# Shared up products among the gating steps, wide one-hot tables, down sums between two ups, an output stage on pairs of tiles

## The chip, the core and the metric

The kernel runs on one core of one Trainium2 chip, in one launch. The metric is the device time of that core in microseconds. TensorE (PE) multiplies matrices, VectorE (DVE), ScalarE (ACT) and GpSimd (POOL) work on tiles of up to 128 partitions, and SyncE (SP) issues transfers; ScalarE and GpSimd issue transfers too. The engines run at the same time and wait for each other by semaphores.

## The reference

A Macaron block on x of 4 x 1024 tokens with 256 features, in float32:

```
x = x + 0.5 * FFN(LN(x));  x = x + Attention(LN(x));  x = x + 0.5 * FFN(LN(x))

FFN:  scores = sigmoid(x @ gate.T)              # 8 experts
      w, idx = top_k(scores, 2);  w = 2.5 * w / sum(w)
      shared = (silu(x @ Wg.T) * (x @ Wu.T)) @ Wd.T          # 352 wide
      routed = sum over the 2 picked experts of w * expert(x) # 176 wide each
Attention: 16 heads of 16, causal softmax, output projection with bias
```

Both FFNs use the same weights. The normalised tokens are sent only to the two experts that each has picked.

## The kernel before

x stays in on-chip memory as 32 tiles of 128 tokens (`X`). A float32 product is done as three passes of a faster format: each operand is split in a high part (a copy in that format, on ScalarE) and a low part (what is left, subtracted on VectorE or GpSimd), and TensorE adds high x high, high x low and low x high (`split_passes`).

Each feed-forward has three stages. `front_stage` (L125) normalises all tokens, scores them for the experts, prepares the experts' weights, sorts the picks into blocks of one expert each, and makes the list of tokens per block (`tok_u`). `expert_stage` gathers these tokens and runs the experts, and isn't changed. `combine_stage` (L941) does the shared units for 24 of the 32 tiles and adds the routed rows, gathered back. Between the two feed-forwards stands the attention: `project_stage` (L1239), `softmax_stage` (L1474), `output_stage` (L1873).

**Front.** Eight gating steps q handle four tiles (512 tokens) each. In a step VectorE normalises the tiles of step q+2 into one of two buffers (`normalise`, L467), TensorE transposes those of step q (`transpose_x`, L641), ScalarE rounds them (`x_high`, L352) and VectorE subtracts (`x_low`, L473); ScalarE issues the store of the normalised rows (`keep_xn`, L358), which must have landed before `normalise` of step q+2 may overwrite the buffer; TensorE computes the scores (`logits`, L652) and turns them (L661). Windows 0 and 1, eight tiles, come last (`GATED`), since their transposed values must live on: they get their shared units here. ScalarE rounds an expert's weights in four instructions (`expert_high`, L394 and L396) and GpSimd subtracts (`expert_low`, L324). After the sigmoid (L415) VectorE runs a chain of small operations, each waiting for the one before (`find`, `choose`, `weigh`, `place`, `slots`, `divide`, L511 to L572). Among these stand the shared units of windows 0 and 1: six `up` products (L675), each followed by `silu` (ScalarE, L373), `gated_h` (VectorE, L481), `h_high` (ScalarE, L387) and a subtraction (GpSimd L330, or VectorE `h_low_2`, L488), then `down` and `add_shared` (L494). Last, `one_hot` makes for each of 64 groups of 128 picks two tables (`TSEL` L588, `RSEL` L590) of one VectorE instruction each, which TensorE multiplies (`tokens`, L706) to get the token list.

**Combine.** Six windows w of four tiles. TensorE does `up(w,0)`, the transposes of window w+1, `down(w-1)`, `up(w,1)`, `up(w,2)`. `down(w-1)` waits for the last `h_low` of window w-1, which VectorE makes after `gated_h` (L1072) and ScalarE's `h_high` (L1040). VectorE also adds the routed rows (`add_routed`, L1108) and the shared sums (`add_shared`, L1093).

**Output.** SP loads the output weights and bias, then the rows of x saved in `x_scratch`; GpSimd adds the bias to them (L1926). For each of 32 tiles ScalarE copies the attention's rows, TensorE transposes, ScalarE and VectorE split, TensorE multiplies, VectorE adds to the rows (L1977) and takes statistics (L1965).

## Time and profile before

| | us |
|---|---|
| median of 3 runs (1397.09, 1402.78, 1401.51) | 1401.51 |
| profiled execution, its own time | 1398.17 |
| span of the profiled execution | 1396.5 |
| first feed-forward: loading, front, experts, combine | to 18.5, 131, 286, 401 |
| attention: project, softmax, output | to 503, 968.5, 1020 |
| second feed-forward: front, experts, combine | to 1131, 1287, 1396.5 |
| mean granted clock of TensorE, as a share of full speed | 0.92 |

Over the span TensorE is busy 85%, VectorE 72%, ScalarE 55%, GpSimd 38%. In a timeline a row has the start and length in us, the engine, the line, what is written from what, the shapes and the count; the bracket at its end is how long the engine sat idle before and which engine's instruction it waited for.

### The profile page before, as it was taken

How to read it: one execution, taken by the hardware profiler on the slowest of the kernel's cores; microseconds unless marked ns; L12 is line 12 of the kernel's file. 1: busy time of each engine (PE TensorE's matmuls, PEld its weight loads, DVE VectorE, ACT ScalarE, POOL GpSimd, SP SyncE). 2: the span in 40 equal slices, each digit the busy share in tenths (PEclk: the TensorE clock that was granted, in tenths of full speed). 3: DMA queues.
4: the chain of work that ended last, by engine and by line, in shares of the span. 5: the costliest groups of instructions: out<-in, count | busy, mean ns of one | idle time of the engine just before them, and what ended most of it. 6: DMA issues, size and time to landing. Idle time of an engine off the chain costs nothing. (4 is left out here: it accounts for less than half of the span.)

```text
span 1396.5 us, 39221 instructions
## 1 busy us (share of the span) xinstructions
PE 1183.4 (85%) x13796; PEld 880.3 (63%) x13796; DVE 1010.5 (72%) x2409; ACT 766.3 (55%) x1845; POOL 529.7 (38%) x738
## 2 busy tenths in 40 slices
PE   1864999988849969999998999997858559998896
PEld 1643999967738825555554555543745549998775
DVE  6587666647768878988987888871785966664576
ACT  1640666653226616777776777876536226665521
POOL 0551444345524512323322233232515334442565
PEclk9785999989969979999999999999878869999899
DMA  5510444422255651222221222101235014443344
GB/s 180 179 38 16 126 131 133 122 74 82 80 175 171 221 108 45 68 60 57 68 60 50 60 61 64 38 4 57 76 98 163 16 56 132 131 132 99 106 126 127
DMA packets 96404, 132.45 MB, mean 95 GB/s; under 512 B 15660, under 2 KB 81132, under 8 KB 96236
## 3 DMA queue, kind: packets, MB, share of 16 engines
q1 hardware_dynamic: 74732, 86.07, 20.3%
q0 software_dynamic: 13056, 35.67, 9.1%
q10 hardware_dynamic: 8448, 8.39, 1.8%
q8 instruction: 116, 1.90, 0.6%
q14 instruction: 52, 0.43, 0.1%
HBM read 81.35 MB, written 48.23 MB: 93 GB/s over the span
## 5 line engine op out<-in xcount | busy, mean ns | idle before, releaser
L1705 ACT ACTIVATE s_PR<-s_ps_b 128x512 f32<-128x512 f32 (+3 forms) x768 | 331.2, 496 | 122.6 <-PE s_ps_b L1816 117.9
L1725 DVE TENSOR_REDUCE s_MX<-s_ps_a 128x1 f32<-128x512 f32 (+3 forms) x608 | 357.9, 654 | 49.8 <-PE s_ps_a L1794 47.0
L1816 PE MATMUL s_ps_b<-QO,KO 99*32 99x512 bf16 (+3 forms) x3072 | 216.9, 329 | 7.4 <-issue 3.7
L1681 POOL TENSOR_SCALAR_AFFINE_SELECT s_PR<-s_PR 128x256 f32<-128x256 f32 x256 | 103.0, 405 | 305.7 <-ACT s_PR L1705 299.8
L1794 PE MATMUL s_ps_a<-KO,QO 96*32 96x512 bf16 (+3 forms) x3072 | 211.7, 337 | 1.5 <-DVE s_MX L1725 1.2
L786 POOL DMA_INDIRECT f_XG<-xn_scratch,f_tok_u x144 | 136.0, 945 | 200.3 <-PE f_ps_x L882 138.6
L997 POOL DMA_INDIRECT f_YG<-y_scratch,f_slots_u x128 | 125.4, 980 | 113.4 <-DVE X L1108 48.6
L1833 PE MATMUL s_ps_o<-s_PR,s_VG 128*17 128x512 f32 (+3 forms) x1536 | 158.8, 488 | 1.0 <-POOL s_PR L1681 0.6
L892 PE MATMUL f_ps_u<-f_W,f_xh 128*128 x576 | 153.8, 349 | 0.0
L1816 PEld LDWEIGHTS s_ps_b<-QO,KO 99*32 99x32 bf16 x3072 | 81.4, 96 | 90.0 <-ACT s_PR L1705 43.2
L1794 PEld LDWEIGHTS s_ps_a<-KO,QO 96*32 96x32 bf16 x3072 | 80.9, 99 | 68.7 <-DVE s_MX L1725 25.0
L914 PE MATMUL f_ps_y<-f_W,f_hh 112*128 (+1 forms) x576 | 121.1, 303 | 1.0 <-DVE f_hh L846 0.7
L1789 PE MATMUL s_ps_a<-s_neg,s_identb 128*32 128x128 bf16 (+2 forms) x1408 | 92.7, 252 | 9.9 <-POOL s_identb L1646 9.3
L839 DVE TENSOR_TENSOR f_xl<-f_ps_x,f_xh 128x256 fp32r<-128x256 f32 x144 | 61.1, 425 | 52.0 <-ACT f_xh L811 48.7
L892 PEld LDWEIGHTS f_ps_u<-f_W,f_xh 128*128 128x128 f32 x576 | 95.5, 193 | 0.2 <-issue 0.2
L892 PE MATMUL f_ps_u<-f_W,f_xl 128*128 x288 | 94.7, 329 | 0.0
L811 ACT ACTIVATE f_xh<-f_ps_x 128x256 fp32r<-128x256 f32 x144 | 54.8, 380 | 72.1 <-PE f_ps_x L882 71.8
L858 DVE TENSOR_TENSOR f_H<-f_SG,f_ps_u 128x176 f32<-128x176 f32 x144 | 48.6, 338 | 58.7 <-issue 49.7
L914 PEld LDWEIGHTS f_ps_y<-f_W,f_hh 112*128 112x128 f32 (+1 forms) x576 | 87.9, 190 | 2.3 <-issue 2.2
L826 ACT ACTIVATE f_SG<-f_ps_u 128x176 f32<-128x176 f32 x144 | 45.8, 318 | 70.3 <-issue 57.6
L805 ACT ACTIVATE f_YS<-f_ps_y 128x256 f32<-128x256 f32 x144 | 55.3, 384 | 37.8 <-PE f_ps_y L914 37.8
L1040 ACT ACTIVATE f_hh<-f_H 128x512 fp32r<-128x512 f32 (+1 forms) x36 | 22.7, 631 | 90.3 <-PE f_ps_y L1189 36.9
(217 smaller groups left out, 2691.2 us busy)
## 6 DMA issues: line engine op xcount, KB each, us to landing
y_scratch<-f_YS SPq DMA_DIRECT2D x144, 128.0 KB
qk_scratch<-p_QK SPq DMA_DIRECT2D x32, 384.0 KB, 3.1
QO<-qk_scratch SPq DMA_DIRECT2D x96, 128.0 KB, 2.8
KO<-qk_scratch SPq DMA_DIRECT2D x96, 128.0 KB, 2.7
xn_scratch<-f_XN ACTq DMA_DIRECT2D x16, 512.0 KB, 2.9
f_RAW<-in_w_up SPq DMA_DIRECT2D x16, 352.0 KB, 3.1
X<-in_x SPq DMA_DIRECT2D x4, 1024.0 KB, 9.2
x_scratch<-X SPq DMA_DIRECT2D x1, 4096.0 KB
```

The lines of the kernel that those rows point to most:

```text
L786: nc.gpsimd.indirect_dma_start(out=XG[:, j % 4, :], out_offset=None, in_=xn_dram[:, :], in_offset=bass.IndirectOffsetOnAxis(ap=tok_u[:, j: ...
L839: nc.vector.tensor_tensor(xs[1][:, k % 2, :], ps_x[k % 2][:, 0:D], xs[0][:, k % 2, :].bitcast(F32), ALU.subtract).then_inc(xl_done, 1)
L892: last = nc.tensor.matmul(ps_u[k % 2][:, 0:2 * FF], xs[a][:, k % 2, c * P:(c + 1) * P], W_at[:, ds(offset + ((S.UL if b else S.UH) + c * 2 ...
L914: last = nc.tensor.matmul(ps_y[b][:, 0:D], h, W_at[0:h.shape[0], ds(offset + at, D)], start=i == 0, stop=i == len(plan) - 1)
L997: nc.gpsimd.indirect_dma_start(out=YG[:, t % RING, c, :], out_offset=None, in_=y_dram[:, :], in_offset=bass.IndirectOffsetOnAxis(ap=slots_ ...
L1681: nc.gpsimd.affine_select(out=tile, in_=tile, compare_op=ALU.is_ge, fill=0.0, base=0, pattern=[[0, 2], [1, P]], channel_multiplier=-1)\
L1705: nc.scalar.activation(PR[:, u // 2 % SLOTS, u % 2, 0:W - lo], ps_b[u % RING][:, lo:W], ACT.Exp, scale=SCALE).then_inc(exp_done, 1)
L1725: nc.vector.tensor_reduce(MX[:, h:h + heads, i, s], ps_a[slot][:, 0:heads * keys].rearrange("p (h n) -> p h n", h=heads), AX.X, ALU.max).t ...
L1789: nc.tensor.matmul(scores[strip, :, keys - P:keys], identb[:, strip], neg[:, 0:heads, :], start=True, stop=False, skip_group_check=True)
L1794: last = nc.tensor.matmul(ps_a[slot][strip, at:at + keys], QO[k][0:R, h, i * P + strip.start:i * P + strip.stop], KO[k][0:R, h, s * W:s * ...
L1816: last = nc.tensor.matmul(ps_b[u % RING][strip, lo:W], KO[k][0:RM, h, i * P + strip.start:i * P + strip.stop], QO[k][0:RM, h, hf * W + lo: ...
L1833: last = nc.tensor.matmul(ps_o[32 * h:32 * h + V1, lo:W], VG[k][:, i, h * V1:(h + 1) * V1], PR[:, (2 * n + h // 2) % SLOTS, h % 2, 0:W - l ...
```

## The change

- Front: the gating steps go in the order of the windows, 0 first. The six `up` products of windows 0 and 1 stand in steps 2 to 7, one each, with their silu, `gated_h`, `h_high` and subtractions. Their transposed tiles stay in the space of experts 6 and 7; later steps use a buffer of their own, `XT`. The shared weights have a raw buffer of their own (`RAWS`), so the loads of experts 0 and 1 no longer wait for the shared weights' subtraction. Temporaries of the selection lie in buffers that are free by then, so the chain after the sigmoid waits for their last readers.
- Tables: for eight groups together, one VectorE comparison of 8 x 72 and one of 8 x 128 columns, with operands repeated by a step of 0; ScalarE multiplies each of the eight by the token's number (`token_ids`).
- Combine: `down(w-1)` stands between `up(w,1)` and `up(w,2)`; the split h has a buffer for each of two windows; `add_shared(w-1)` moves behind `h_low(w,1)`.
- Attention: output weights and bias are loaded and split in `project_stage`; the rows of the first eight tiles are loaded, and the bias added to them, in the last groups of `softmax_stage`. `output_stage` works on 16 pairs of tiles, with a whole bank of 512 columns for each.

```diff
-    GATED = tuple(range(NF, NW)) + tuple(range(NF))
+        RAWS = sb("RAWS", [P, 4 * HF + HC * D])
+        XT = sb("XT", [P, 2, 2 * 2 * 4 * P], F32R)
...
             def load_expert(n):
                 e, b = n, n % 2
-                if n == 0:
-                    sp.wait_ge(shared_lo, 2 + HC)
...
-            for n in range(XBLOCK - 1):
-                expert_low(n)
+            expert_low(0)
             h_low(0, 0)
+            expert_low(1)
             h_low(0, 1)
-            expert_low(XBLOCK - 1)
+            expert_low(2)
+            expert_low(3)
             h_low(1, 0)
+            expert_low(4)
             h_low(1, 1)
-            for n in range(XBLOCK, E):
+            for n in range(5, E):
                 expert_low(n)
...
+            def token_ids(n):
+                act.wait_ge(onehot, n + 1)
+                if n >= 2:
+                    act.wait_ge(tok_done, n - 1)
+                for g in range(CH):
+                    last = nc.scalar.activation(TSEL[:, n % 2, g, :], EQT[:, n % 2, g, :], ACT.Copy,
+                                                scale=id_f[:, n * CH + g:n * CH + g + 1])
+                last.then_inc(ids, 1)
             for q in range(NW):
+                if q >= 3:
+                    h_high(*divmod(q - 3, HC))
                 x_high(q, 0)
                 x_high(q, 1)
                 keep_xn(q)
                 if q >= 1:
                     copy_logits(q - 1)
-                if q == 2:
+                if q == 1:
...
-                if q >= 4:
-                    expert_high(q - 4)
+                if q >= 2:
+                    expert_high(q - 2)
+                    silu(*divmod(q - 2, HC))
+            h_high(NF - 1, HC - 1)
             copy_logits(NW - 1)
             act.wait_ge(gate_done, NW)
+            act.wait_ge(shared_lo, 2 + HC)
             nc.scalar.activation(SC[:, :, :].rearrange("p t e -> p (t e)"), ps_gate[:, 0:E * NT],
                                  ACT.Sigmoid).then_inc(sig_done, 1)
-            silu(0, 0)
-            expert_high(4)
-            h_high(0, 0)
...
+            for n in range(NW - 2, E):
+                expert_high(n)
             act.wait_ge(pre_done, 1)
...
+            for n in range(8):
+                token_ids(n)
...
             def one_hot(n):
                 if n >= 2:
                     dve.wait_ge(tok_done, n - 1)
-                for g in range(CH):
-                    at = n * CH + g
-                    nc.vector.tensor_scalar(TSEL[:, n % 2, g, :], row_h[:, 0:NJ], TF[:, at:at + 1], id_f[:, at:at + 1],
-                                            ALU.is_equal, ALU.mult)
-                    last = nc.vector.tensor_scalar(RSEL[:, n % 2, g, :], row_h[:, :], RF[:, at:at + 1], None,
-                                                   ALU.is_equal)
-                last.then_inc(rows, 1)
+                part = slice(n * CH, (n + 1) * CH)
+                nc.vector.tensor_tensor(EQT[:, n % 2, :, :], row_h[:, 0:NJ].unsqueeze(1).to_broadcast([P, CH, NJ]),
+                                        TF[:, part].unsqueeze(2).to_broadcast([P, CH, NJ]),
+                                        ALU.is_equal).then_inc(onehot, 1)
+                nc.vector.tensor_tensor(RSEL[:, n % 2, :, :], row_h[:, :].unsqueeze(1).to_broadcast([P, CH, P]),
+                                        RF[:, part].unsqueeze(2).to_broadcast([P, CH, P]),
+                                        ALU.is_equal).then_inc(rows, 1)
...
                 x_low(q, 1)
                 if q + 2 < NW:
                     normalise(q + 2)
+                if q == 5:
+                    h_low_2(0)
+                if q >= 2:
+                    gated_h(*divmod(q - 2, HC))
+            h_low_2(1)
             dve.wait_ge(sig_done, 1)
+            dve.wait_ge(hl_pool, 2 * NF)
+            for k in range(2):
+                dve.wait_ge(xn_out[k], 16 * (NW // 2))
             find(0)
             choose(0)
-            gated_h(0, 0)
             find(1)
-            gated_h(0, 1)
             choose(1)
...
+            for n in range(8):
                 one_hot(n)
+                if n == 1:
+                    add_shared(2)
+                if n == 3:
+                    add_shared(3)
+            units()
...
                 if q >= 2:
                     turn_logits(q - 2)
+                if q == 2:
+                    pe.wait_ge(shared_lo, 2)
+                if q >= 2:
+                    up(*divmod(q - 2, HC))
...
-            up(0, 0)
-            up(0, 1)
-            up(0, 2)
+            down(0)
             counts()
-            up(1, 0)
-            down(0)
-            up(1, 1)
-            up(1, 2)
-            tokens(0)
             down(1)
-            for n in range(1, 8):
+            for n in range(8):
                 tokens(n)
...
                 if w >= 1:
                     add_routed()
-                    add_shared(w - 1)
...
                 h_low(w, 1)
                 add_routed()
+                if w >= 1:
+                    add_shared(w - 1)
...
                 up(w, 0)
                 if w + 1 < NW:
                     transpose_window(w + 1)
+                up(w, 1)
                 if w >= 1:
                     down(w - 1)
-                up(w, 1)
                 up(w, 2)
...
+            sp.dma_start(WOR[:, :, :], w_out.rearrange("(c p) f -> p c f", p=P)).then_inc(out_in, 16)
+            sp.dma_start(BO[:, :], b_out.rearrange("(a f) -> a f", a=1).to_broadcast([P, D])).then_inc(out_in, 16)
...
+                if n == 6:
+                    pool.wait_ge(out_hi, 1)
+                    nc.gpsimd.tensor_tensor(WO[1][:, :, :], WOR[:, :, :], WO[0][:, :, :].bitcast(F32),
+                                            ALU.subtract).then_inc(out_lo, 1)
...
+                if isinstance(w, int) and w == 1:
+                    act.wait_ge(out_in, 32)
+                    nc.scalar.activation(WO[0][:, :, :], WOR[:, :, :], ACT.Copy).then_inc(out_hi, 1)
...
+                    if g == NG - 3 and n == 0:
+                        sp.dma_start(X0[:, :, :], x_dram[0:FIRST_ROWS * P, :].rearrange("(t p) d -> p t d", p=P)
+                                     ).then_inc(rows_in, 16)
...
+                    if n == 3 and g == NG - 2:
+                        pool.wait_ge(rows_in, 16)
+                        nc.gpsimd.tensor_tensor(X0[:, :, :], X0[:, :, :],
+                                                BO[:, :].unsqueeze(1).to_broadcast([P, FIRST_ROWS, D]),
+                                                ALU.add).then_inc(biased, 1)
...
-            for t, k in steps(dve, NT, 4):
-                if until(t, 1, NT):
-                    x_low(t + 1, (k + 1) % 4)
...
+            for p in range(NP):
+                k = p % 4
+                if p + 1 < NP:
+                    x_low(p + 1, (k + 1) % 4)
+                at = 2 * p - FIRST_ROWS
+                rows = X0[:, 2 * p:2 * p + 2, :] if at < 0 else XI[:, at:at + 2, :]
+                dve.wait_ge(y_done, p + 1)
+                if at >= 0:
+                    dve.wait_ge(biased, at // 4 + 1)
+                if p >= 1:
+                    dve.wait_ge(x_done, p)
+                nc.vector.tensor_tensor(X[:, 2 * p:2 * p + 2, :], ps_y[k][:, :].rearrange("p (i d) -> p i d", i=2),
+                                        rows, ALU.add).then_inc(x_done, 1)
+                if p >= 1:
+                    statistics(p - 1)
```

## Rows read from the trace of the kernel before

**Rows 1.** Stages by window: busy us (instructions) of PE, PEld, DVE, ACT, POOL; clock, DMA share.
```profile
68.00:131.00 63.00, 35.02 (x210) 28.74 (x208) 56.73 (x182) 15.67 (x31) 17.49 (x16) 0.74 0.09 27
287.00:401.00 114.00, 92.14 (x480) 76.73 (x480) 78.53 (x156) 39.22 (x72) 61.76 (x64) 0.89 0.25 75
...
1020.00:1068.70 48.70, 30.29 (x161) 21.99 (x162) 31.25 (x93) 25.72 (x49) 19.39 (x23) 0.77 0.53 165
...
1288.00:1396.50 108.50, 88.18 (x480) 73.46 (x480) 67.47 (x124) 39.48 (x72) 63.66 (x64) 0.93 0.40 117
```

**Rows 2.** The normalised tiles XN: time from the issue of a store to its landing.
```profile
DMA to landing us min/median/max: 2.9/2.9/6.5
```

**Rows 3.** Timeline of the first front: VectorE, GpSimd and ScalarE.
```profile
44.50 1.37 DVE L467 TENSOR_SCALAR f_XN<-X,MV,f_RSTD 128x256 f32<-128x256 f32 x4
...
54.44 3.19 POOL L324 TENSOR_TENSOR f_W<-f_RAW,f_W 128x704 fp32r<-128x704 f32 x3 [1.52 <-ACT f_W L394]
55.23 2.87 DVE L467 TENSOR_SCALAR f_XN<-X,MV,f_RSTD 128x256 f32<-128x256 f32 x4
...
68.01 0.42 DVE L511 TENSOR_REDUCE f_M<-f_SC 128x32 f32<-128x256 f32 x1 [5.35 <-ACT f_SC L415]
68.47 0.42 DVE L512 TENSOR_TENSOR f_EQ<-f_SC,f_M 128x256 f32<-128x256 f32 x1
...
74.16 2.30 DVE L512 TENSOR_TENSOR f_EQ<-f_SC,f_M 128x256 f32<-128x256 f32 x1
...
130.44 0.22 DVE L631 TENSOR_SCALAR f_tok_u<-f_ps_gate 128x72 uint32<-128x72 f32 x1
...
139.77 0.32 ACT L826 ACTIVATE f_SG<-f_ps_u 128x176 f32<-128x176 f32 x1 [1.52 <-issue]
```

**Rows 4.** VectorE's groups by shape, to 140 us: busy us, mean ns, idle.
```profile
L590 DVE TENSOR_SCALAR f_RSEL<-f_row_h,f_RF 128x128 f16<-128x128 f16 x64 | 16.1, 252 | 0.0
...
L526 DVE TENSOR_TENSOR f_SEL<-f_OH 128x256 bf16<-128x256 f32 x1 | 2.3, 2312 | 0.0
...
L578 DVE TENSOR_TENSOR f_GE<-f_row_f,f_CT 128x576 f32<-128x576 f32 x1 | 0.7, 749 | 0.0
```

**Rows 5.** ScalarE's groups by shape, whole span; same columns.
```profile
L1017 ACT ACTIVATE f_XN<-X,f_OFF,f_RSTD 128x256 f32<-128x256 f32 x48 | 24.8, 589 | 5.9 <-PEq L65 5.9
...
L1934 ACT ACTIVATE o_AT<-X 128x256 f32 x24 | 9.9, 412 | 0.1
...
L415 ACT ACT_TABLE_LOAD x2 | 2.6, 1283 | 0.0
...
L346 ACT ACTIVATE f_RSTD<-f_RSTD 128x32 f32<-128x32 f32 x2 | 0.5, 229 | 6.8 <-DVE f_RSTD L457 6.8
```

**Rows 6.** The chain of work that ended last, second combine: start, us, what.
```profile
1299.56 8.33 PE f_ps_u L1175 x36
1307.88 0.87 PE f_ps_x L1162 x8
...
1309.20 4.57 PE f_ps_y L1189 x36
...
1324.00 0.64 ACT f_hh L1040
...
1325.41 6.06 PE f_ps_y L1189 x36
```

**Rows 7.** VectorE's timeline, first combine.
```profile
319.91 0.69 DVE L1072 TENSOR_TENSOR f_H<-f_H,f_ps_u 128x512 f32<-128x512 f32 x1 [2.59 <-PE f_ps_u L1175]
...
336.47 0.69 DVE L1072 TENSOR_TENSOR f_H<-f_H,f_ps_u 128x512 f32<-128x512 f32 x1 [1.94 <-PE f_ps_u L1175]
```

**Rows 8.** Timeline of the output stage, VectorE and GpSimd.
```profile
974.35 0.43 DVE L1954 CAST o_Wh<-o_WR 128x512 fp32r<-128x512 f32 x1 [6.11 <-DMA o_BO<-in_b_out]
...
976.94 18.74 POOL L1926 TENSOR_TENSOR o_XI<-o_XI,o_BO 128x1024 f32<-128x1024 f32 x8 [11.38 <-DMA o_XI<-x_scratch]
...
1019.01 0.74 DVE L1965 BATCH_NORM_STATS2 ST<-X 128x6 f32<-128x256 f32 x2
```

More of the change, by code:

```diff
@@ L685, in down @@
                         pe.wait_ge(x_done, 2 * w + pair - 1)
-                    elif pair == 1:
-                        pe.wait_ge(pre_copied, 2)
                     for i in range(2):
@@ L1942, in _, with fix_rows @@
-            for t in range(3):
-                fix_rows(t, t)
-            x_high(0, 0)
-            for t, k in steps(act, NT, 4):
-                if until(t, 3, NT):
-                    fix_rows(t + 3, (k + 3) % 4)
-                if until(t, 1, NT):
-                    x_high(t + 1, (k + 1) % 4)
+            def fix_rows(p, k):
+                if since(p, 4):
+                    act.wait_ge(xT_done, p - 3)
+                nc.scalar.activation(AT[:, k, :], X2[:, ds(p * (2 * D), 2 * D)], ACT.Copy).then_inc(row_ready, 1)
@@ new lines, in x_high @@
+            def x_high(p, k):
+                act.wait_ge(xT_done, p + 1)
+                if since(p, 4):
+                    act.wait_ge(y_done, p - 3)
+                nc.scalar.activation(xs[0][:, k, :, :], ps_x[k][:, :].rearrange("p (c n) -> p c n", c=2),
+                                     ACT.Copy).then_inc(xh_done, 1)
+            for p in range(3):
+                fix_rows(p, p)
+            x_high(0, 0)
+            for p, k in steps(act, NP, 4):
+                if until(p, 3, NP):
+                    fix_rows(p + 3, (k + 3) % 4)
+                if until(p, 1, NP):
+                    x_high(p + 1, (k + 1) % 4)
@@ L1980, in _, with x_low, statistics @@
-            dve.wait_ge(x_done, NT)
-            statistics(NT - 1)
+            def x_low(p, k):
+                dve.wait_ge(xh_done, p + 1)
+                nc.vector.tensor_tensor(xs[1][:, k, :, :], ps_x[k][:, :].rearrange("p (c n) -> p c n", c=2),
+                                        xs[0][:, k, :, :].bitcast(F32), ALU.subtract).then_inc(xl_done, 1)
+            def statistics(p):
+                for i in range(2):
+                    nc.vector.bn_stats(ST2[:, ds(12 * p + 6 * i, 6)], X2[:, ds(p * (2 * D) + i * D, D)]).then_inc(stats, 1)
```

237 lines of the change are left out of this document (96 added, 141 removed).

## The prediction, made before the result was known

> **What bounds the kernel now.** I read the engines' shares, then the work of each stage as windows of time, then within each changed stage the timeline or the chain of work, because no engine is the limit everywhere and a share over the span hides that. The span splits into the two feed-forwards (front 112 us, experts 153, combine 114 and 108.5) and the attention (project 102, softmax 465, output 51). Experts and softmax aren't touched. In the touched stages the reader should see who is nearly full [rows 1]. In the front's second half, between the sigmoid and the token list, VectorE works 56.7 of 63 us and TensorE waits for it. In the gating half nobody is full (TensorE 30 of 49, VectorE 31): a loop through a store sets the pace. In combine TensorE leads (92 of 114, 88 of 108.5), VectorE next (78.5, 67.5). The output stage starts late, on its weights [rows 8].
>
> The gating loop is this: normalise(q+2) overwrites the buffer of step q, so it waits until ScalarE's store of step q has landed. That takes 2.9 us at the median, 6.5 at worst [rows 2]. Today a step takes about 5 us, as normalise(q+2) and the issue of the next store are all else that lies in the loop.
>
> **Front, gating half.** The six shared ups move from behind the sigmoid into steps 2 to 7, and the loop grows. In the new order gated_h(q-2) stands behind normalise(q+2) on VectorE; ScalarE's h_high of it stands ahead of the two x_high of step q+1, and these ahead of the store of q+1. So one turn is: landing 2.9 [rows 2]; normalise, four instructions, 1.37 alone or 2.87 while GpSimd subtracts [rows 3], I take 2.9, since GpSimd now also does three h_low; gated_h 0.69 [rows 7]; h_high 0.64 [rows 6]; one x_high 0.6, the same kind of copy; handovers 0.3. Sum 8.0. TensorE's own work in a step is 8 transposes 0.87, 12 up matmuls at 8.33/36 each = 2.78 [rows 6], and logits about 1.4 at the same rate: 5.1, so it hides, as long as it is fast; the granted clock in this half was 0.77 [rows 1].
>
> Up to step 3 little changes: its store goes out near 46.9 us. Steps 4, 5 and 6 follow at 8.0, plus 0.7 for h_low_2: 71.6. Step 7 needs no normalise, 5.4 by TensorE's work and handovers: 77.0. The tail (last up 2.8, gated_h 0.7, h_high 0.6, logits copy and turn 1.6, table load 1.28 [rows 5], sigmoid 0.4) is 7.4: sigmoid done at 84.4. Today it is at 68.0 [rows 3]. Cost +16.4; in the second front (gating 48.7 us, [rows 1]) 65.9 against 48.7, +17.2. Bounds: turns of 6.5 (normalise at 1.37) give 78, landings of 6.5 each give 95.
>
> **Front, second half.** Today 62.7 us from 68.0 to 130.66 [rows 3]. After: find and choose, twelve operations at 0.42 long and 0.46 apart [rows 3], 5.5; the transposed sum 0.7; contention, since GpSimd still has three experts to subtract and an operation of 0.42 took 2.30 then [rows 3], 4.5; two add_shared at 0.65, 1.3; weigh, five short operations at 0.24, 1.2; place, five of 256 columns at 0.46 and six short ones at 0.2, 3.6 with a strided one; slots, four of 256 columns, two of them strided, 2.2; divide, six short ones, 1.4. Sum 20.4. The short ones are estimates from the 128x32 and 256-column rows. Gone are the four gated_h, the waits for ups and most of the handovers.
>
> The tables: today 64 pairs of small instructions; the 128-column one costs 252 ns [rows 4], a pair about 0.37 apart, 2.96 for a batch of eight. After, a batch has one VectorE comparison of 576 columns and one of 1024, and eight small ScalarE copies with the token's number as scale. VectorE: the nearest row is a wide comparison of 576 columns with a repeated operand, 749 ns [rows 4]; 0.6 without its overlap, 1.1 for 1024: 1.8 with gaps. ScalarE: 32 columns take 229 ns [rows 5], 72 then 263; two operands by pointer raise 256 columns from 412 to 589 [rows 5], so one adds 88; less the overlap of neighbours, 0.26 apart, 2.07 for eight. ScalarE paces it: first comparison 0.75 + 8 x 2.07 + last matmuls and tok_u 1.0 = 18.3. Together 38.7, or 23.9 us less than today. The expert loads that start earlier are behind nothing. The net is -7.5 in the first front and -6.7 in the second: **-14.2**. Bounds per front: +3.2 (landings 6.5) and -20.5 (turns 6.5, half the contention).
>
> One row speaks the other way: a two-operand instruction with 16-bit output and a strided view took 2312 ns for 256 columns [rows 4], partly GpSimd's doing. That is the upper bound of a comparison, a rival below; I stay near the 749, which has the same kind of repeated operand.
>
> A rule on this bears both ways. The Trainium skill (VectorE: DVE Perf Modes, "The perf-mode tier table (the rule you actually need)") lets an operation on two 16-bit tensors run at two elements a cycle; the microarchitecture page of the Trainium skill (Vector Engine (DVE) Microarchitecture Reference, 5.1) has it at one element when an operand repeats one element. By the first a batch on VectorE would be near 0.95, by the second 1.8; no row here shows a 16-bit two-tensor operation of this shape.
>
> **Table loads.** With silu ahead of the sigmoid the function table changes once more per feed-forward, 1.28 us each [rows 5]. The reload for the experts' silu stands in ScalarE's idle time ahead of it (1.52 us before the first of them, [rows 3]); cost 0, at most 1.3 each if that idle is gone. The Trainium skill (ScalarE: Activation LUTs, "What ACT_TABLE_LOAD costs") states 1283 ns, as the row has it, and about 1380 ns more to drain: by that the two would cost some 2.3 us in all, within the range.
>
> **Combine.** down(w-1) moves from ahead of up(w,1) to behind it, with h doubled by window so that the values aren't overwritten. Today it waits for the last h_low of the window before: the chain of the second combine goes from the ups through gated_h, h_high (1324.00, 0.64) and h_low to the down, which starts 0.77 after h_high's end, at 1325.41 [rows 6]. A period is 16.2 (1309.20 to 1325.41, [rows 6]), 16.6 in the first by the same step of VectorE (319.91 to 336.47, [rows 7]). TensorE needs 8.33 + 0.87 + 4.57 = 13.8 [rows 6]. VectorE needs 78.5/6 = 13.1 in the first, plus two waits of 0.64 for ScalarE = 14.4; 67.5/6 plus the same = 12.4 in the second [rows 1]. So the new periods lie about 0.4 above these, 14.8 and 14.5, as VectorE or TensorE is next and neither runs without gaps. Five of the six downs have such a wait: 5 x (16.6 - 14.8) = -9 and 5 x (16.2 - 14.5) = -8.5, **-17.5**. Bounds 0 (add_shared, now later, holds the routed sums up, and the wait only changes its name) to -14 and -12.
>
> **Output.** Today VectorE waits 6.11 us for the bias load before it rounds the weights (done 975.5), and the first add waits for GpSimd, which started at 976.94 after 11.38 idle [rows 8]. The end is 1019.75 [rows 8]. After, weights are rounded in the project stage and the first eight tiles have their bias. The first pair: copy 0.6, eight transposes, x_high 0.6, x_low 0.7, 12 matmuls: y near 974.7. Then 16 pairs; each costs VectorE 2 x 0.6 (512 columns) and two statistics at 0.33 = 1.87, TensorE 8 transposes and 12 matmuls 1.85; with handovers 2.1. GpSimd's six biases (2.34 each for four tiles, [rows 8]) take 2 pairs each, done ahead. End 974.7 + 33.7 = 1008.4: **-11**. Bounds -5.5 (a pair 2.5, twice a tile's pace of today) and -15.4 (1.85 each).
>
> **What moves into project and softmax.** The weight load and a rounding (ScalarE 0.64, GpSimd about 1.2) enter the project stage, whose pace TensorE sets; the load stands behind a 4 MB store on SP's queue, and is first needed a quarter of the stage later. If it landed late, ScalarE would wait with its x_high queued behind. The bias of eight tiles (2 x 2.34 = 4.7 us on GpSimd, [rows 8]) stands late in softmax between two masks. I take **+0.5**; 5 if the mask then comes late and probabilities wait.
>
> **Sum.** The profiled execution took 1398.2; 1398.2 - 14.2 - 17.5 - 11 + 0.5 = 1356.0. The median of the three runs shown is 3.3 higher; I add 1: **1357**.
>
> **Rivals.**
> B, the gating half is cheaper: turns of 6.5 and little contention, 13 less per front: 1331. For it: normalise alone takes 1.37. Against: GpSimd has work in each step.
> B2, one-hot tables faster than ScalarE's 2.07: if its scaled copies run 0.175 apart, the pointer costing nothing, 1.4 a batch, and VectorE needs half its 1.8, 8 x 0.67 = 5.4 less per front: 1346. The first of the two rules above would give VectorE's part of that. Against: the pointers in [rows 5] did cost.
> C, the stores land at 6.5 in each turn, as the slowest did [rows 2], with three more loads beside them: +10.6 per front: 1378.
> D, combine gains nothing: VectorE is the next limit, in both combines: 1374.5.
> E, slower: the wide comparisons cost what the 2312 ns row hints. Without GpSimd's wait some 1.1 us for 256, 4.4 ns a column, 7.0 us a batch for 1600 columns in place of 2.07: +39 per front: 1435. It decides from a batch of 5.1 us (3.2 ns a column) on. Against: 749 for 576 is 1.3.
> F, the change does nothing in sum: C and D together, 1395.
>
> **How the numbers follow.** Forecast, A, 0.52 (its own range 1343 to 1372, each term half way to its bounds), B 0.15, B2 0.05, C 0.13, D 0.10, E 0.03, F 0.02. The range 1331 to 1380 takes in B to C; what lies outside is E, F, half of B below 1331 and a quarter of C above 1380, 0.05 + 0.08 + 0.03 = 0.16. Faster by over 0.5%, which is about what a measurement of this kernel can tell: A to D with B2, 0.95, less 0.01 for what no case names, 0.94; within 0.5%, F and that 0.01, 0.03; slower, E, 0.03.
>
> **What would show it.** Stores of XN 8 us apart in the gating half (6.5 or 11.7 speak for B or C); the first sigmoid's end near 84; tok_u some 7 us earlier than its 130.66; a batch of tables of 2.1 us, paced by ScalarE's copies; in combine the down's wait for h_low gone and a period near 14.4; the first y of output near 6 us after the stage's start and pairs 2.1 apart. Wrong would make it: a slow comparison; a gating loop paced by TensorE at a lower granted clock; a down that now waits for add_shared; or a transfer at the start of output that was hidden.

## The result

The changed kernel takes **1371.75 us** at the median of 10 runs (1363.14 to 1379.99); the kernel before takes 1400.59 (10 runs, 1395.32 to 1404.10). The ratio is **0.9796, with a 95% interval of 0.9767 to 0.9825**: 28.8 us faster. The forecast was 1357, a gain of 44; the result is inside the range of 1331 to 1380, and 15 us above its middle. Two terms of the sum were larger than forecast, and one, the largest, did not come at all.

The profiled execution took 1361.09 (span 1359.0). A second profile of the same kernel, taken in experiment 1, took 1381.34 (span 1379.3); there the kernel before was slower too, 1407.29 at the median. The spans are cut at the same marks in every profile (the statistics of a feed-forward, the token list `tok_u`, the first gather of `YG`, project's statistics, the first maximum of softmax, the first copy of output). Times in us:

| | span | front 1 | experts 1 | combine 1 | project | softmax | output | front 2 | experts 2 | combine 2 |
|---|---|---|---|---|---|---|---|---|---|---|
| before | 1396.5 | 107.7 | 157.8 | 115.4 | 98.0 | 467.3 | 56.3 | 105.4 | 158.3 | 107.4 |
| changed | 1359.0 | 97.0 | 158.3 | 111.2 | 98.6 | 468.1 | 41.0 | 97.0 | 158.4 | 106.4 |
| changed, second profile | 1379.3 | 97.3 | 158.6 | 120.9 | 98.7 | 468.6 | 40.8 | 97.0 | 158.3 | 116.0 |
| forecast of the difference | -42.2 | -7.5 | 0 | -9 | +0.5 with softmax | | -11 | -6.7 | 0 | -8.5 |

Read the two profiles of the changed kernel against each other first: every stage agrees within 0.5 us, but combine, which differs by 9.7 and 9.6. Without combine the two profiles are 32.3 and 31.3 us shorter than that of the kernel before. The median gain of 28.8 therefore leaves about 3 us that the two combines together have lost.

### The front after

Two stores of the normalised tiles, in the timeline of ScalarE's queue (start, length, engine, line; the one between them, at 60.10, follows below), and VectorE's normalise of one step with its wait:

```profile
52.99 0.37 ACTq L366 DMA_DIRECT2D xn_scratch<-f_XN  x1
...
68.09 0.37 ACTq L366 DMA_DIRECT2D xn_scratch<-f_XN  x1
```

```profile
56.97 2.33 DVE L476 TENSOR_SCALAR f_XN<-X,MV,f_RSTD 128x256 f32<-128x256 f32 x4 [1.72 <-DMA xn_scratch<-f_XN]
59.21 0.67 DVE L490 TENSOR_TENSOR f_H<-f_H,f_ps_u 96x512 f32<-96x512 f32 x1
...
81.15 0.42 DVE L520 TENSOR_REDUCE f_M<-f_RAWS 128x32 f32<-128x256 f32 x1 [1.49 <-ACT f_RAWS L436]
...
101.75 0.76 DVE L596 TENSOR_TENSOR f_LT<-f_row_h,f_TF 128x576 f16<-128x576 f16 x1
...
103.56 0.75 DVE L596 TENSOR_TENSOR f_LT<-f_row_h,f_TF 128x576 f16<-128x576 f16 x1
...
119.79 0.23 DVE L640 TENSOR_SCALAR f_tok_u<-f_ps_gate 128x72 uint32<-128x72 f32 x1 [0.41 <-PE f_ps_gate L715]
```

ScalarE behind that normalise:

```profile
59.92 0.63 ACT L393 ACTIVATE f_hh<-f_H 96x512 fp32r<-96x512 f32 x1 [2.69 <-DVE f_H L490]
60.10 0.37 ACTq L366 DMA_DIRECT2D xn_scratch<-f_XN  x1
60.46 1.06 ACT L361 ACTIVATE f_XT<-f_ps_x 128x512 fp32r<-128x512 f32 x2
```

The loop is the one forecast but for its last links: normalise waits for the landing of the store (1.72), and the stores are 7.11 and 7.99 apart, the latter in the step that has `h_low_2` as well. The store goes out 0.18 us after `h_high` has started, while `h_high` still runs and ahead of the `x_high` at 60.46; so these two are hardly in the loop. VectorE's first operation behind the sigmoid stands at 81.15, where it stood at 68.01 [rows 3]; from there to the end of `tok_u` it is 38.9 us in place of 62.7. The landings of the stores:

```profile
DMA to landing us min/median/max: 2.9/3.8/4.5
```

The tables, as groups by shape to 140 us (busy, mean ns, idle), against 16.1 us for the 64 narrow ones of one kind before [rows 4]:

```profile
L599 DVE TENSOR_TENSOR f_H<-f_row_h,f_RF 128x1024 f16<-128x1024 f16 x8 | 9.7, 1217 | 0.0
...
L596 DVE TENSOR_TENSOR f_LT<-f_row_h,f_TF 128x576 f16<-128x576 f16 x8 | 6.0, 752 | 0.1
```

```profile
L411 ACT ACTIVATE f_XN<-f_LT,f_id_f 128x72 f16<-128x72 f16 x64 | 16.0, 340 | 9.2 <-DVE f_LT L596 9.2
```

Windows of the front's gating half and of its second half (columns as in [rows 1], whose first row is the second half before):

```profile
18.50:81.00 62.50, 48.42 (x235) 35.14 (x236) 40.22 (x101) 36.30 (x70) 30.80 (x33) 0.94 0.49 149
...
81.00:120.00 39.00, 17.84 (x137) 15.84 (x136) 37.04 (x62) 20.30 (x75) 6.51 (x6) 0.68 0.03 10
```

VectorE is busy 37.0 of 39 us of the second half; it was 56.7 of 63 before. It still sets this half, with a third less to do.

### Combine after

The two combines as windows of the first profile of the changed kernel, against the second and fourth row of [rows 1]:

```profile
277.00:388.00 111.00, 91.09 (x480) 76.03 (x480) 78.52 (x167) 39.69 (x73) 64.09 (x65) 0.88 0.26 77
...
1251.00:1359.00 108.00, 90.25 (x480) 75.65 (x480) 66.91 (x124) 39.33 (x72) 64.04 (x64) 0.90 0.40 117
```

TensorE's waits in the first combine (line waiting and what for: total us, times, longest), of the kernel before, then of the first and of the second profile:

```profile
PE f_ps_y L1189 <- DVE f_hl L1079: 13.0, 5, 5.1
```

```profile
PE f_ps_u L1182 <- issue: 5.5, 4, 2.0
PE f_ps_y L1196 <- issue: 4.9, 1, 4.9
...
PE f_ps_u L1182 <- DVE f_H L1078: 2.1, 1, 2.1
```

```profile
PE f_ps_u L1182 <- ACT f_H L1038: 8.7, 3, 2.9
PE f_ps_y L1196 <- DVE f_hl L1085: 6.0, 1, 6.0
```

The down's five waits for `h_low` are one, at the last down, which nothing follows. In their place the *up* products (L1182) wait, five times in the first profile and six in the second: once at the stage's start (1.4), otherwise for a bank that silu or `gated_h` of the window before has not emptied. (The first profile puts most of these waits down to "issue"; they stand at the same place.) The work of VectorE is the same (78.5 us in the kernel before and in the first profile). None of its idle time in these first combines is put down to a gathered row, so the rows themselves were there in time.

### Output after

The first addition of the kernel before; then VectorE's first addition in the changed kernel, the last, and the statistics behind it:

```profile
979.42 0.42 DVE L1977 TENSOR_TENSOR X<-o_ps_y,o_XI 128x256 f32<-128x256 f32 x1 [3.25 <-POOL o_XI L1926]
```

```profile
961.79 0.69 DVE L2003 TENSOR_TENSOR X<-o_ps_y,X 128x512 f32<-128x512 f32 x1 [1.73 <-PE o_ps_y L2031]
...
990.09 0.69 DVE L2003 TENSOR_TENSOR X<-o_ps_y,o_XI 128x512 f32<-128x512 f32 x1 [0.52 <-PE o_ps_y L2031]
990.70 1.40 DVE L1989 BATCH_NORM_STATS2 ST<-X 128x6 f32<-128x256 f32 x4
```

The first addition comes 6.5 us after the stage's start at 955.3 (forecast 6.2), and the sixteen are (990.09 - 961.79)/15 = 1.89 apart, not 2.1. By its own ends the stage took 51.5 us before (968.23 to 1019.75, [rows 8]) and takes 36.8 now. Of these 14.7 us, 4.7 lie ahead of the first addition (11.2 us after the start before, 6.5 now) and 10.0 behind it.

### The profile page after: what moved, and what is told of

Same layout as the page of the kernel before. It is cut to its first block and busy times, and to the rows that moved or that the text cites. A ratio compares the mean times of both kernels' runs of the same rounds, so it can differ in the third digit from the quotient of the medians.

```text
span 1359.0 us, 38859 instructions
## 1 busy us (share of the span) xinstructions
PE 1174.7 (86%) x13796; PEld 874.2 (64%) x13796; DVE 984.1 (72%) x2151; ACT 794.3 (58%) x1944; POOL 535.3 (39%) x738
## 5 line engine op out<-in xcount | busy, mean ns | idle before, releaser
L1182 PE MATMUL f_ps_u<-f_xh,f_WUh 128*128 128x512 f32 (+1 forms) x144 | 61.3, 426 | 9.8 <-issue 6.9
L888 PE MATMUL f_ps_x<-ident,f_XG 128*128 128x128 f32 x288 | 56.6, 279 | 11.9 <-DMA f_XG<-xn_scratch,f_tok_u 11.9
```

Of the source, the lines that this page charges most:

```text
L1182: last = nc.tensor.matmul(ps_u[(2 * n + a) % 4][0:used, :], WU[b][:, c, a, at:at + used], xs[x][:, w % 2, c, :], start=i == 0, stop=i == 5)
```

## The experiments

What was to be explained: where the 17.5 us of combine went. One theory is that the new order only moves the wait. Between `up(w,2)` and `up(w+1,1)`, which needs its banks, stand `up(w+1,0)` and the transposes, 3.7 us of TensorE's work; before, the down stood there as well. By it the old order in the changed kernel would be a few us slower, and spreading the down over both places would win. The rival is that the order is not what sets the pace, and that something with a varying cost does. The other experiments take the remaining parts of the change one at a time. "The changed kernel" is the base of every diff. Experiments 1 to 4, 5 to 8 and 9 to 10 ran on one chip each, so times compare directly within such a group, and between groups by their ratio to the kernel before on the same chip.

**1. The changed kernel again**, on the chip of experiments 2 to 4.

> The changed kernel as it is, for a second profile. Theory A (the combine's moved down sums traded one wait for another, in every execution): the stages repeat within 2 us, combine at 106 to 109 us in both feed-forwards. Theory B (the new order is worth its 17 us, and the one profiled execution lost most of it to stalls that come and go): a combine falls to 102 or below in this profile, or differs by over 3 us from 108.2 and 106.4. The time should stand 28 us (24 to 33) under the kernel before.

Measured: 1382.55 us, ratio 0.9803 (0.9765 to 0.9840). The ratio repeats. The profile gave the third row of the table, with combine 9.7 and 9.6 us longer: A's repetition within 2 us did not come, and of B's two signs the spread did, but upward, and the fall to 102 did not. Four of its windows have a gap ahead of the second up, three of them of 2.9 us. TensorE's first up product after the wait, and ScalarE's silu that it waits for:

```profile
315.40 0.50 PE L1182 MATMUL f_ps_u<-f_xh,f_WUh 128*128 128x512 f32 x1 [2.94 <-ACT f_H L1038]
...
333.62 0.79 PE L1182 MATMUL f_ps_u<-f_xh,f_WUh 128*128 128x512 f32 x1 [2.88 <-ACT f_H L1038]
```

```profile
314.75 0.59 ACT L1038 ACTIVATE f_H<-f_ps_u 96x512 f32<-96x512 f32 x1 [6.85 <-remote]
...
332.97 0.59 ACT L1038 ACTIVATE f_H<-f_ps_u 96x512 f32<-96x512 f32 x1 [6.83 <-remote]
```

A window takes 18.2 us here (314.75 to 332.97), longer than the 16.2 to 16.6 before the change [rows 6, 7]. ScalarE is idle for 6.8 us ahead of that silu at 314.75, although the half of the third up that it reads is recorded as over at 307.3. What it waits for has no releaser in the profile ("remote"). The ends of matmuls are modelled in a profile, so it doesn't tell whether the product was late or only the word of it. Behind the gap TensorE is slower for a while. Windows of this profile, one ahead of the gap, one in it, two behind it:

```profile
304.00:311.00 7.00, 7.00 (x40) 5.75 (x39) 5.38 (x11) 2.04 (x4) 5.33 (x6) 1.00 0.31 94
311.50:315.40 3.90, 0.96 (x9) 0.64 (x7) 1.05 (x3) 0.59 (x1) 1.38 (x2) 1.00 0.32 92
316.00:319.80 3.80, 3.80 (x11) 2.99 (x10) 3.03 (x8) 2.08 (x4) 0.94 (x1) 0.55 0.00 0
319.80:326.00 6.20, 6.20 (x46) 5.59 (x45) 5.60 (x12) 1.61 (x3) 4.86 (x5) 1.00 0.38 108
```

The granted clock is 1.00, then 0.55 (most of it at the lower level, 1.2 GHz) behind the 3.9 us in which TensorE was busy for 0.96, and 1.00 again. So a gap costs its own length and, as an estimate from these windows, some 1.7 us more (3.8 x 0.45).

**2. The old order in combine** (`old_combine`), the rest as changed.

```diff
-        hs = [sb("hh", [P, 2, HC, 4 * P], F32R), sb("hl", [P, 2, HC, 4 * P], F32R)]
+        hs = [sb("hh", [P, HC, 4 * P], F32R), sb("hl", [P, HC, 4 * P], F32R)]
...
-                up(w, 1)
                 if w >= 1:
                     down(w - 1)
+                up(w, 1)
                 up(w, 2)
```

with `add_shared` where it stood before.

> The changed kernel with the combine stage of before (down sums ahead of the second up, one buffer for h). Theory A: the combine part of the change is worth 5 us in all (2 to 8), so this kernel is 5 us slower than the changed one. Theory B: it is worth 13 to 18 us, so this kernel is that much slower.

Measured: 1372.23 us, 0.9747 (0.9718 to 0.9776), 10 us below the changed kernel on the same chip, though the two intervals overlap a little. Combine took 117.2 and 109.4, between the changed kernel's two profiles. The new order is thus not worth 17.5 us with the gathers present, nor anything: if it moves the time, it is upward. Both expectations were for a slower kernel, so both failed, the first theory's too. Its profile has the old wait back:

```profile
PE f_ps_y L1195 <- DVE f_hl L1085: 14.1, 5, 5.1
```

**3. The down in halves** (`spread`): pair 0 of `down(w-1)` between `up(w,1)` and `up(w,2)`, pair 1 after `up(w,2)`; `add_shared` follows in halves.

```diff
                 if w >= 1:
-                    down(w - 1)
+                    down(w - 1, (0,))
                 up(w, 2)
+                if w >= 1:
+                    down(w - 1, (1,))
```

> The changed kernel with the down sums of a window split: the first pair of tiles stays between the second and the third up, the second pair goes behind the third up, and its shared sum is added behind the last h_low. Theory A: in the changed kernel only one up and the transposes (3.7 us of TensorE) lie between the third up of a window and the second of the next, which needs the same banks of PSUM and so waits for silu and the product; with half a down sum more between them (2.2 us) that wait goes, and periods fall from 16.3 to 14.5-15: 6 to 8 us less per combine, 12 to 16 in all. Theory B: no such wait sets the pace, 0 (within 3 us).

Measured: 1367.32 us, 0.9716 (0.9688 to 0.9744): 15 us below the changed kernel on the same chip, with intervals apart. Combine took 110.4 and 112.9 in its profile, within what the changed kernel's two profiles show. It has good windows, 13.8 us from one `gated_h` to the same of the next window (319.49 to 333.26) with no wait of `gated_h` between, and bad ones like this, in ScalarE's timeline:

```profile
317.38 0.60 ACT L1038 ACTIVATE f_H<-f_ps_u 128x512 f32<-128x512 f32 x1 [5.90 <-remote]
```

The gain fits the first theory's reason, more of TensorE's work between the release of a bank and its next use, but the interval overlaps that of the old order, and the same unexplained idle is there.

**4. `gated_h` ahead of normalise** (`gated_first`), which takes `gated_h` out of the gating loop behind the landing.

```diff
-                if q + 2 < NW:
-                    normalise(q + 2)
                 if q == 5:
                     h_low_2(0)
                 if q >= 2:
                     gated_h(*divmod(q - 2, HC))
+                if q + 2 < NW:
+                    normalise(q + 2)
```

> The changed kernel with VectorE's product of silu and up (gated_h) ahead of the normalise of step q+2 in each gating step. Theory A (the loop through the store, normalise, gated_h, h_high, x_high sets the step): normalise with its wait for the store leaves the loop of h, a step falls from 7.1 to about 5.5, four steps of each front, 5 us less per front, 9 in all (5 to 12). Theory B (TensorE or ScalarE sets the step, the wait for the store is covered): within 2 us.

Measured: 1366.61 us, 0.9698 (0.9656 to 0.9739). The fronts took 92.0 and 91.4 in place of 97.0 and 97.0. The stores and the sigmoid's end, in its timeline:

```profile
50.60 0.37 ACTq L366 DMA_DIRECT2D xn_scratch<-f_XN  x1
...
56.42 0.43 ACTq L366 DMA_DIRECT2D xn_scratch<-f_XN  x1
```

```profile
76.37 0.42 DVE L520 TENSOR_REDUCE f_M<-f_RAWS 128x32 f32<-128x256 f32 x1 [1.48 <-ACT f_RAWS L436]
```

The step is 5.8 us where it was 7.1, and the sigmoid comes 4.8 earlier. So the loop through landing, normalise, `gated_h` and store is what paced the gating half, and `gated_h` need not lie in it. In its gating half no wait of VectorE is put down to a landing any more; `gated_h` waits four times, 7.7 us in all, for its up product instead. The whole gained 15.9, more than the two fronts' 10.6; the rest is within what combine varies by.

**5. No gathers in combine** (`no_gather`). It leaves out the gathered rows: `YG` is zero, and a one-column fill by GpSimd stands for each gather.

```diff
-                    nc.gpsimd.indirect_dma_start(
-                        out=YG[:, t % RING, c, :], out_offset=None, in_=y_dram[:, :],
-                        in_offset=bass.IndirectOffsetOnAxis(ap=slots_u[:, c, t:t + 1], axis=0)
-                    ).then_inc(gathered[t % RING], 16)
+                    nc.gpsimd.memset(PAD[:, 2 * t + c:2 * t + c + 1], 0.0).then_inc(gathered[t % RING], 16)
```

> The changed kernel without the gathers of routed rows in both combine stages: the rows that VectorE adds are zeros written once, and GpSimd only signals (the output lacks the routed experts). Theory P (the gathers' transfers and the work of issuing them disturb TensorE or VectorE in some windows): both combine stages fall to 100 to 103 us, six periods of 13.8 and the ends, in every execution. Theory Q (the order on TensorE alone makes it late: the second up of a window waits for silu of the third up of the one before): a combine stays at 108 or above, and ScalarE's long idle ahead of the third silu stays.

Measured: 1338.16 us, 0.9544 (0.9508 to 0.9579), with runs from 1337.22 to 1340.28 only. Combine took 102.1 and 95.4. Its first combine, as a window and as TensorE's waits:

```profile
277.50:377.00 99.50, 87.51 (x480) 73.99 (x480) 76.89 (x156) 38.10 (x72) 5.82 (x65) 0.91 0.00 1
```

```profile
PE f_ps_y L1197 <- DVE f_hl L1086: 4.9, 1, 4.9
PE f_ps_x L1170 <- ACT f_XN L1024: 4.4, 1, 4.4
PE f_ps_u L1183 <- DVE f_xl L1071: 1.4, 1, 1.4
```

Only the waits at the stage's two ends are left. VectorE has as much to do as with gathers (76.9 us), and `gated_h` runs window after window at TensorE's own 13.8, as here:

```profile
305.75 0.67 DVE L1079 TENSOR_TENSOR f_H<-f_H,f_ps_u 128x512 f32<-128x512 f32 x1
...
319.52 0.67 DVE L1079 TENSOR_TENSOR f_H<-f_H,f_ps_u 128x512 f32<-128x512 f32 x1
```

So the gathers cost combine 9 to 19 us in the first and 11 to 21 in the second feed-forward. In the first combines of experiments 5, 9 and 10 no wait of ScalarE or VectorE is put down to "remote". With the gathers went most of the variation of this kernel; that all of it is theirs isn't shown, as experiment 6, with gathers, varies by 3.3 us and experiment 10, without, by 6.8.

**6. Both improvements** (`both`): experiments 3 and 4 together.

> Down sums split by pair, and gated_h ahead of normalise, together. If the two gains are of different stages they add: fronts 92 us each, combines as in the split kernel (110 to 113), 25 us under the changed kernel on the same chip, some 50 (3.6%) under the kernel before. If the step in the gating half only moves its wait, less than 20.

Measured: 1350.05 us, 0.9627 (0.9597 to 0.9657), the fastest of the kernels that compute everything, 1348.5 to 1351.8, and 54 us below the kernel before, where some 50 were expected. Fronts 92.2 and 91.6, combine 107.7 and 109.6.

**7. The narrow tables** (`narrow`): the 64 pairs of small comparisons of before, in the changed kernel; the two wide comparisons and ScalarE's copies go.

```diff
+                for g in range(CH):
+                    at = n * CH + g
+                    nc.vector.tensor_scalar(TSEL[:, n % 2, g, :], row_h[:, 0:NJ], TF[:, at:at + 1], id_f[:, at:at + 1],
+                                            ALU.is_equal, ALU.mult)
+                    last = nc.vector.tensor_scalar(RSEL[:, n % 2, g, :], row_h[:, :], RF[:, at:at + 1], None,
+                                                   ALU.is_equal)
```

> The changed kernel with the one-hot tables of before: 64 pairs of small VectorE instructions, no copies on ScalarE. A batch of eight then takes 2.96 us in place of 2.0: eight batches, 7 to 8 us more in each front (97 to 105), 15 in all. Rival: the chain is paced by something else (TensorE's table products, the units), then under 3 us per front.

Measured: 1387.69 us, 0.9883 (0.9843 to 0.9923). The fronts took 105.9 and 106.6, so the wide tables are worth 8.9 and 9.6 us of them, somewhat more than the 7 to 8 expected. What is left between this and before (107.7 and 105.4) is the rest of the front's change, the moved ups above all: -1.8 and +1.2, nothing in sum.

**8. Output weights loaded late** (`late_weights`): the load and both roundings go from project to the start of output; the rows with their bias stay early.

```diff
+            dve.wait_ge(weights_in, 16)
+            nc.vector.tensor_copy(WO[0][:, :, :], WR[:, :, :]).then_inc(weights, 1)
+            dve.wait_ge(weights, 1)
+            nc.vector.tensor_tensor(WO[1][:, :, :], WR[:, :, :], WO[0][:, :, :].bitcast(F32),
+                                    ALU.subtract).then_inc(weights, 1)
```

> The changed kernel with the output weights loaded and rounded at the start of the output stage again, on VectorE; bias, first rows and pairs as in the change. If the early weights are worth their share of the gain of 14.7 us: the output stage grows from 41 to 44 or 45 us (3 to 4 us, the weights being ready 7.3 us after its start in place of TensorE starting at 4). Rival: the load lands under the first transposes, below 1 us, and all of the gain is from pairs and the early bias.

Measured: 1370.46 us, 0.9781 (0.9742 to 0.9820). Output took 43.6 in place of 41.0: early weights are worth 2.6 us of the stage's 15, less than the 3 to 4 expected. Whole times cannot show it, as combine varies by more. Pairs and the early bias were not taken apart; the 10.0 us behind the first addition fall in the part that pairs pace.

```profile
958.67 0.43 DVE L1987 CAST WOh<-o_WR 128x512 fp32r<-128x512 f32 x1 [3.68 <-DMA o_WR<-in_w_out]
```

**9. Ordinary loads in place of gathers** (`plain_rows`), in the first combine only: SP loads as many rows of the same size in plain order, so the routed rows there are other tokens'; the second combine still gathers.

```diff
+                for t in range(NT):
+                    if t >= RING:
+                        sp.wait_ge(added, t - RING + 1)
+                    for c in range(TOP_K):
+                        at = (TOP_K * t + c) * P
+                        sp.dma_start(YG[:, t % RING, c, :], y_dram[at:at + P, :]).then_inc(gathered[t % RING], 16)
```

> The changed kernel where the first combine gets as many rows by ordinary loads from SP's queue in place of GpSimd's gathers (the same number and size, other rows, so the sums are wrong); the second combine is as changed. Theory P1 (GpSimd's work of issuing gathers is what makes TensorE late): the first combine falls to 100 to 103 us, as without gathers. Theory P2 (the transfers into on-chip memory do it, whoever issues them): it stays at 110 to 121, like the second one against its own 95.

Measured: 1352.95 us, 0.9667 (0.9630 to 0.9704). Its first combine as a window:

```profile
277.00:377.00 100.00, 86.86 (x480) 73.68 (x480) 76.93 (x156) 38.11 (x72) 0.00 (x0) 0.92 0.29 85
```

The first moves 85 GB/s, as much as the gathers did (77), and takes 101.6 us by the marks, as without any rows; GpSimd is idle in it. The second, with gathers, takes 106.6. The bytes are not what costs; that they come as gathers, issued by GpSimd, is. (The run changes the issuing engine and the scattered order of the rows together, and doesn't tell these apart.)

**10. The old order without gathers** (`no_gather_old`): experiments 2 and 5 together; it leaves out the gathered rows.

> The order of before in both combine stages (down sums ahead of the second up), the rest as changed, and no gathers. If the wait for h_low that the change takes away is real and only the gathers hide the gain: 7 to 9 us more in each combine than the changed order without gathers (102.1 and 95.4), so 109 to 111 and 102 to 104. If the order is worth nothing even undisturbed: within 2 us of them.

Measured: 1342.67 us, 0.9590 (0.9565 to 0.9616). Combine took 101.4 and 96.1, against 102.1 and 95.4 in the new order. TensorE's wait for `h_low`:

```profile
PE f_ps_y L1196 <- DVE f_hl L1086: 4.3, 3, 2.9
```

Of the five waits and 14.1 us of experiment 2, three and 4.3 us are left, 2.9 of them at the last down; so most of the wait went with the gathers. By these two profiles the order is worth nothing where they are absent, as TensorE's 13.8 us set the window with either. The times leave room: this profile is of the fastest of four executions (1338.2 to 1345.0), and the ratios of the two orders, 0.9590 and 0.9544, are some 6 us apart in favour of the new order, with intervals that just overlap. A gain of a few us without gathers is not ruled out; 7 to 9 in each combine fits neither profile.

## Why the prediction was right where it was, and where it failed

**Combine, -17.5: this step failed.** Measured: -4.2 and -1.0 in one profile, +5.5 and +8.6 in the other. The step read the wait for `h_low` in the chain [rows 6] as a product of the order, and took what TensorE and VectorE need by themselves (13.8 and 14.4) as the next limit. The limit was right: 13.8 is what a window takes without gathers. The cause was not. The wait came with the gathers, under which ScalarE and VectorE see a product late that is recorded as finished, and between windows it was nearly gone in the old order too when they were left out (1.4 us in experiment 10). The kernel before shows the lateness as well. TensorE's last matmul of the up product that the `gated_h` at 319.91 [rows 7] reads:

```profile
315.73 0.39 PE L1175 MATMUL f_ps_u<-f_xl,f_WUh 128*128 128x512 f32 x1
```

It is recorded as over at 316.1, 3.8 us before that `gated_h` starts. The silu that `gated_h` needs as well was over at 317.6, so 2.3 us are left in which all that it reads is recorded as done; the next down then waited 2.2 us for `h_low`. A change of order could only give it another place, and with less of TensorE's work between the release of a bank and its next use, the new place, `up(w+1,1)`, is no better, and by experiments 1 and 2 perhaps worse. The lower bound that the prediction gave, that the wait only changes its name, is what came, but at the up, for another reason than the `add_shared` named there. Rival D, combine gaining nothing, was right in its size and named VectorE as the cause, which experiment 5 rules out.

What stays open: why ScalarE and VectorE go on from TensorE's results up to 6.8 us late while GpSimd issues gathers, and why one profile has more and longer gaps (four windows, 2.9 us and more each) than the other (three, 1.9 to 2.3). Experiments 5, 9 and 10 show the gathers as the condition; neither the path by which they act has been shown, nor whether GpSimd's issuing or the scattered rows count. That it is the bytes in flight is ruled out by experiment 9.

**Gating half, +16.4: the loop right but for its last links, size 3.3 too large.** The sigmoid came 13.1 later, not 16.4. The steps are 7.1 rather than 8.0. Three terms were off: from a store's issue to the normalise behind its landing it took 4.0 (52.99 to 56.97) and not 2.9; normalise took 2.2 and not 2.9; and `h_high`, `x_high` and the handovers, 1.5 in the sum, cost only 0.2, since the store goes out 0.18 us after `h_high` starts. The last is the link that the prediction had wrong here, and the other two partly cancel. Experiment 4 shows the loop itself. Rival C is out, as no landing was over 4.5 where the slowest before was 6.5 [rows 2]; B's turn of 6.5 was not reached by this order of instructions, and a turn of 5.8 was by another.

**Second half, -23.9: right.** 38.9 us against 38.7, and by parts 20.6 up to the first comparison and 18.3 from there, against 20.4 and 18.3. A batch is paced by ScalarE's eight copies, 16.0/8 = 2.0 us against 2.07; VectorE's two comparisons, 1.8 us (101.75 to 103.56), are close behind. Experiment 7 shows that the tables carry about the front's whole gain. Front in sum: -10.7 and -8.4 by the marks, against -7.5 and -6.7.

The comparison of 1024 columns of two 16-bit operands took 1217 ns, 1.19 ns a column, and that of 576 took 752, as long as the 749 of the 32-bit one [rows 4]. Rival E, 4.4 ns a column, is out by the same row; with ScalarE at 2.0 a batch, B2 is out too. The Trainium skill (Vector Engine (DVE) Microarchitecture Reference, 5.1) has a two-source operation on 16-bit operands at one element a cycle where one of them repeats one element; the trace agrees with it, as 16 bits were no faster than 32. The Trainium skill (VectorE: DVE Perf Modes, "The perf-mode tier table (the rule you actually need)") has such operations on 16-bit tensors at two elements a cycle; by that 1024 columns would take, as an estimate, about half of 1217 ns, and this trace doesn't show it for these operands.

**Table loads, 0: right for the reload.** ScalarE's timeline, the load ahead of the first silu and the one ahead of the experts':

```profile
39.23 1.15 ACT L402 ACTIVATE f_W<-f_RAW 112x256 fp32r<-112x256 f32 x3
40.40 1.28 ACT L381 ACT_TABLE_LOAD   x1
41.81 0.60 ACT L381 ACTIVATE f_H<-f_ps_u 128x512 f32<-128x512 f32 x1
...
127.76 1.28 ACT L832 ACT_TABLE_LOAD   x1
129.19 0.32 ACT L832 ACTIVATE f_SG<-f_ps_u 128x176 f32<-128x176 f32 x1 [0.15 <-issue]
```

From `tok_u`'s end to the experts' first silu it is 9.2 us, against 9.1 before (130.66 to 139.77, [rows 3]): the reload is under other work. The load takes 1.28, and from the end of the activation ahead of it (40.38) to the start of the silu behind it, it is 1.43 in all. The Trainium skill (ScalarE: Activation LUTs, "What ACT_TABLE_LOAD costs") has 1283 ns for the load, which agrees, and about 1380 ns more for a drain, which the 1.43 leaves no room for; the measurement decides.

**Output, -11: 3.7 too small.** The start was right to 0.3. The pairs are 1.89 apart, where the prediction added up 1.85 for TensorE and 1.87 for VectorE and put 0.23 of handovers on top. These handovers don't show: both engines run nearly without a gap, as the window of the pairs has it (TensorE 27.7 of 28 us, VectorE 27.0). The 1.85 was made up of eight transposes and twelve matmuls; the trace has four and twelve to a pair, so the figure came out right with a wrong count.

```profile
962.00:990.00 28.00, 27.66 (x230) 26.93 (x228) 26.99 (x57) 12.97 (x23) 12.94 (x6) 1.00 0.18 61
```

Sixteen pairs at 0.2 less are 3.3 of the 3.7; the rest is the prediction's rounding of 11.35 to 11.

**Project and softmax, +0.5: +1.4** in the first profile (0.6 and 0.8), within what the stages differ by between runs (project 97.8 to 98.9 and softmax 467.0 to 469.2 over all experiments).

**The sum.** The parts other than combine gave 32.3 and 31.3 us in the two profiles where 24.7 was forecast, and combine cost some 3 us of the median where it was to give 17.5. The two misses pull opposite ways, and the range was wide enough to take in rival D. That the whole fell into it is luck as far as combine goes, the largest term.

## What to carry to other kernels

A wait that is to be removed has a cause of its own; before pricing its removal, ask what made the awaited value late, and look whether the stage's time repeats from run to run. If it doesn't, take the disturbing traffic away once (here by filling in place of gathers) and compare the two orders there: in this kernel these runs separated a difference of order, worth nothing by the profiles and a few us at most by the times, from a disturbance worth 9 to 21 us a stage. When a loop runs through the landing of a store, put behind the landing only what must be there: `gated_h` moved from behind `normalise` to ahead of it gave 5 us a front for no work at all.

## What was not expected of the hardware

- Gathers that GpSimd issues slow a stage that TensorE paces, though VectorE waited for none of their rows in the first combines. 64 of them (990 ns each on GpSimd, row below) cost 9 to 21 us of a combine of about 100, with VectorE's instructions of nearly unchanged length (`add_routed` 486 ns at the mean in the changed kernel and 480 in experiment 5, without them); as many bytes loaded by SP cost nothing (101.6 us against 102.1 in the first combine).
- The cost varies from run to run: the two profiles of the changed kernel differ in combine alone, and its times range from 1363 to 1380, without the gathers from 1337.2 to 1340.3.
- A store that stands behind `h_high` and both `x_high` in ScalarE's program went out 0.18 us after `h_high` had started and before either `x_high` did (59.92, 60.10 and 60.46 above).

The row of the first point is GpSimd's group in the first combine of the changed kernel:

```profile
L1003 POOL DMA_INDIRECT f_YG<-y_scratch,f_slots_u x64 | 63.3, 990 | 54.5 <-DVE X L1114 20.7 <-issue 17.1 <-SPq L963 16.7
```
